# Cross attention of 32 samples: one reciprocal of four softmax sums, placed after the low parts of the sample in front

**Profile.** The page is one execution under the profiler, slowest core; times in us unless marked ns, Lnnn a source line. Parts: engine busy times, 40 slices in busy tenths (PEclk is TensorE's granted clock), DMA queues, the critical chain, the costliest instruction groups (busy, mean ns, idle before and its releaser), DMA issues.

```text
span 3097.8 us, 45959 instructions
## 1 busy us (share of the span) xinstructions
PE 2582.2 (83%) x18425; PEld 1875.7 (61%) x18425; DVE 1783.8 (58%) x4211; ACT 1041.5 (34%) x2389; POOL 517.6 (17%) x532
## 2 busy tenths in 40 slices
PE   6999898899999788886479959999964898986783
PEld 3666556544488677554368847878733777754542
DVE  4555434476511586738731136766577777769756
ACT  2333211133210133223411115554441556524344
POOL 3222200000031100002020023322201333311000
PEclk8989897899999787988689989999986999998786
DMA  3101000222120232000087621111002111100000
GB/s 120 27 22 27 8 27 1 87 68 71 59 74 28 76 116 70 1 3 0 2 343 259 241 80 55 55 47 47 29 0 103 56 61 63 48 31 3 4 0 14
DMA packets 46582, 187.83 MB, mean 61 GB/s; under 512 B 6401, under 2 KB 20129, under 8 KB 41761
## 3 DMA queue, kind: packets, MB, share of 16 engines
q1 hardware_dynamic: 44832, 180.70, 17.1%
q0 software_dynamic: 1536, 4.20, 0.4%
HBM read 174.61 MB, written 9.18 MB: 59 GB/s over the span
## 4 chain that ended last, share of the span: by engine, by line
PE 66%; DVE 19%; ACT 7%; issue 5%; POOL 2%; DMA 1%; DVEq 0%; SPq 0%; POOLq 0%; ACTq 0%
PE bank L522 54%; PE bank L2998 2%; PE bank L532 1%; ACT weights L3027 1%; PE bank L662 1%; PE bank L980 1%; PE bank L2044 1%; DVE L_xattn_scratch L1987 1%; DVE L_xattn_scratch L1985 1%; PE bank L1298 1%; PE bank L4055 1%; DVE stats L599 1%; PE bank L3186 1%; ACT L_xattn_scratch L1029 1%; DVE L_xattn_parts L3384 1%
## 5 line engine op out<-in xcount | busy, mean ns | idle before, releaser
L522 PE MATMUL bank<-L_xattn_parts 128*128 128x258 f32 (+1 forms) x2304 | 416.0, 335 | 28.4 <-DVE L_xattn_parts L3384 12.8
L522 PEld LDWEIGHTS bank<-L_xattn_parts 128*128 128x128 f32 x2304 | 344.8, 193 | 84.0 <-issue 43.0
L3125 POOL TENSOR_SCALAR weights<-weights,L_xattn_scratch 128x257 f32<-128x257 f32 x256 | 234.4, 934 | 487.9 <-DVE L_xattn_scratch L3068 487.9
L522 PE MATMUL bank<-L_ffn_scratch,weights 128*128 128x512 f32 (+2 forms) x548 | 233.3, 585 | 0.0
L522 PE MATMUL bank<-L_ffn_scratch 128*128 128x128 f32 (+4 forms) x1396 | 211.7, 306 | 11.7 <-DVE L_ffn_scratch L3648 10.7
L522 PEld LDWEIGHTS bank<-L_ffn_scratch 128*128 128x128 f32 (+3 forms) x1396 | 177.2, 184 | 39.9 <-issue 17.3
L3027 ACT ACTIVATE weights<-bank,L_xattn_scratch 128x257 f32<-128x257 f32 x256 | 118.2, 473 | 200.6 <-DVE L_xattn_scratch L3063 200.6
L522 PE MATMUL bank<-weights,L_xattn_scratch 128*128 128x512 f32 (+2 forms) x420 | 173.5, 560 | 13.9 <-DVE L_xattn_scratch L1181 10.8
L522 PEld LDWEIGHTS bank<-L_ffn_scratch,weights 128*128 128x128 f32 (+1 forms) x548 | 103.9, 199 | 128.9 <-issue 128.6
L522 PE MATMUL bank<-L_ffn_more_parts,L_ffn_parts 128*128 128x512 f32 x768 | 176.5, 392 | 0.0
L522 PE MATMUL bank<-L_xattn_scratch 128*128 128x64 f32 (+3 forms) x928 | 154.2, 320 | 25.3 <-ACT L_xattn_scratch L1035 16.5
(11 more groups left out here) (511 smaller groups left out, 4907.7 us busy)
## 6 DMA issues: line engine op xcount, KB each, us to landing
L_ffn_scratch<-in_s_Wgu SPq DMA_DIRECT2D x23, 2144.0 KB, 8.4
L_xattn_scratch<-in_ctx SPq DMA_DIRECT2D x54, 579.0 KB, 3.7
weights<-in_s_eW SPq DMA_DIRECT2D x32, 512.0 KB, 3.8
L_xattn_scratch<-in_ctx_twice SPq DMA_DIRECT2D x22, 579.0 KB, 3.8
XN<-in_s_eW SPq DMA_DIRECT2D x32, 256.0 KB, 2.7
L_xattn_scratch<-in_ctx SPq DMA_DIRECT2D x32, 193.0 KB, 2.4
weights<-in_ctx_twice SPq DMA_DIRECT2D x10, 579.0 KB, 3.8
weights<-in_ctx SPq DMA_DIRECT2D x10, 579.0 KB, 3.7
```

Of the source, the lines that this page charges most:

```text
L522: done = pe.e.matmul(out, lhsT=l, rhs=r, start=first and i == 0, stop=stop and i == n - 1)
L3125: g.e.tensor_scalar(p, p, total, None, ALU.mult).then_inc(*g.did("weights_divided"))
```

**Starting point.**

| | before |
|---|---|
| median of 3 runs | 3098.39 us (3092.77 to 3098.83) |
| the profiled execution: its time, its span | 3099.12 us, 3097.8 us |
| granted TensorE clock, mean share | 0.887 |
| PE busy over the span | 2582.2 us (83%) |
| DVE busy | 1783.8 us (58%) |
| ACT busy | 1041.5 us (34%) |
| POOL busy | 517.6 us (17%) |
| L3125, the division on GpSimd, 256 calls | 234.4 us, 934 ns each |

**Task.**

```python
def _L2_xattn_ref(x, context, Wq, Wk, Wv, Wo, bo):
    H, D = (16, 64)                 # L3: 16 heads of 16, with biases on q, k and v
    q, k, v = heads(x @ Wq), heads(context @ Wk), heads(context @ Wv)
    scores = jnp.einsum('bhid,bhjd->bhij', q, k) * D ** (-0.5)
    attn = jax.nn.softmax(scores, axis=-1)
    out = jnp.einsum('bhij,bhjd->bhid', attn, v)
    return out.transpose(0, 2, 1, 3).reshape(...) @ Wo + bo
x = x + _L2_xattn_ref(_layernorm(x), ctx_768, ...)
...
x = x + _L3_xattn_ref(_layernorm(x), ctx_768, ctx_768, ...)
```

**Change tried.** The eight pairs of single columns for maximum and sum become eight columns for the maxima and two tiles of four columns for the sums, one for even and one for odd samples. VectorE makes one reciprocal of four columns for each sample instead of four of one column. It waits for the sample's fourth exponential, and it stands behind the low parts of the sample in front (for sample 0, behind its maxima) instead of ahead of them. GpSimd's four divisions of a sample all wait for that one reciprocal.

```diff
@@ raw_memory
-    m.stat = [(c.tmp(1), c.tmp(1)) for _ in range(2 * RAW_R)]
+    m.most, m.totals = c.tmp(2 * RAW_R), [c.tmp(RAW_R) for _ in range(2)]
+    m.stat = [(m.most[:, i:i + 1], m.totals[i // RAW_R][:, i % RAW_R:i % RAW_R + 1]) for i in range(2 * RAW_R)]
@@ raw_dve, maxima(s)
-        for r in range(RAW_R):
-            i = RAW_R * s + r
-            total = m.stat[i % 8][1]
-            v.wait_ge(at("exponentials", i))
-            v.e.reciprocal(total, total).then_inc(*v.did("totals"))
+        if not s:
+            totals(s)
+
+    def totals(s):
+        total = m.totals[s % 2]
+        v.wait_ge(at("exponentials", RAW_R * s + RAW_R - 1))
+        v.e.reciprocal(total, total).then_inc(*v.did("totals"))
@@ raw_dve, end of weights_to_keys(s)
+        if s + 1 < NB:
+            totals(s + 1)
@@ raw_pool
-        g.wait_ge(c.at("totals", i))
+        g.wait_ge(c.at("totals", i // RAW_R))
```

**Effect.** The edit cost 1.0% of the run time.

| | before | after |
|---|---|---|
| median (runs) | 3095.66 us (4) | 3128.11 us (4) |
| range | 3092.77 to 3098.83 us | 3124.48 to 3130.35 us |
| ratio, 95% interval | | 1.0103 (1.0090 to 1.0115) |
| span of the profiled execution | 3097.8 us | 3129.1 us |
| POOL, the 256 divisions | 234.4 us, 934 ns each | 252.6 us, 1005 ns each |

The change made the kernel 1.0% slower, 32 us, three times the forecast 10 us (3108 us) and outside its range. The loss lies where the change acts. Measured from the first division of an attention to the first matmul of its last finish (L532), L2 took 369.5 us before (1856.90 to 2226.38) and 386.9 us after (1855.61 to 2242.49), L3 326.6 us (2399.77 to 2726.32) and 340.2 us (2414.61 to 2754.85): 17.4 and 13.7 us, together 31.1 of the span's 31.3 us.

What follows compares the result with a forecast made beforehand. TensorE was taken to bound the kernel where the change acts. Delays of 8 tiles at 0.85 us and 8 at 0.75 make 13 us, less 3, giving 3108 us, between 3099 and 3117; chance of slower 0.72.

Steps and rivals of the forecast that it cites:

- fewer reciprocals gain nothing: VectorE, per sample: three reciprocals fewer (about 0.5 us busy) let the low parts start no earlier and gain next to nothing.
- the late start itself: Attention tiles: the later division delays TensorE's transposes, losing about 0.85 us a tile in L2 and 0.75 us in L3.
- The step that failed first: Plain L2 sample: division follows the low parts and one 0.17 us reciprocal, running from near 2005.2 to near 2008.85.
- The step that failed second: Both attentions: 8 tiles of 0.85 and 8 of 0.75 make 13 us, less 3 for first/last tiles and absorbing waits.
- the 3 us that I took off for the tiles: Taken off the 13 us for first and last tiles and for later waits in a tile that absorb some delay.
- The strongest way to end otherwise: TensorE's later waits, in the query-turning step, swallow the delays: time stays at 3098 us; chance 0.22 for within 0.2%.

**Why the prediction was wrong.**

It named the right mechanism and side, and took its size at a third: 10 us against 32.

- Right: fewer reciprocals gain nothing. VectorE's low parts waited 0.32 us for ScalarE's copy before the change and wait 1.50 us for it after.
- Right, the main cause: GpSimd's division of the softmax weights, which only has to be done before TensorE's next transposes, starts behind the low parts and comes too late. TensorE's waits for it went from 1.4 to 23.4 us. With the old order on VectorE, and only the division made to wait for the low parts, the kernel took 3131.5 us against 3098.0 us before: the whole loss. With the one reciprocal of four columns in the old place it took 3104.6 us. So some 26 of the 32 us are the place (28 of the 31 us in the two attentions), and the grouping is the small part.
- Right in size: the late start itself. I forecast 0.85 us a tile of four samples in L2 and 0.75 in L3; with the division back at its old length (the second input of VectorE's subtractions taken from PSUM) it costs 0.93 (49.15 against 48.22 us a tile) and 0.76 us (42.08 against 41.32).
- The step that failed first, "the division starts near 2005.2 and ends near 2008.85": I took the division's 3.66 us from where it ran before. Moved, it runs beside VectorE's subtractions for keys and values, which read two SBUF tensors, and takes 4.39 us. With the second input of these in PSUM it took 3.65 us again, and a clean tile got 0.66 (L2) and 0.84 us (L3) shorter. Over 16 such tiles that is about 12 us, as much as I had for the whole.
- The step that failed second, the sum of one delay a tile, less 3 us "for first and last tiles": the last sample of each attention is missing from it. No scores of a following sample are left there to hide the division, so its delay of some 3.6 us is paid in full: 5.3 us in L2 (17.63 against 12.31 us from the products in front to the finish) and 3.8 us in L3 (15.97 against 12.15), 9.1 us. About 1.7 of L2's 5.3 us are the clock: after the wait, nine transposes took 2.18 us, where they took 1.20 in a plain sample, and the products 7.43 instead of 6.71.
- Sum: 16 tiles of 0.93 or 0.76 us are 13.5, the longer divisions about 12, the last samples 9: 34.6, against 31.1 us measured in the two attentions. The surplus is in the tiles, 25.5 us by this count and 22.0 measured: they are not all alike, and some ran at a lower clock before and after. So the 3 us that I took off for the tiles were about right.
- The strongest way to end otherwise, that later waits of a tile swallow the delay, did not happen: clean tiles are 1.6 us longer.

That the longer division also costs the whole kernel its 12 us isn't shown by a total time. Timed side by side, the kernel without that hold-up took 3135.2 us and the changed one 3130.0 us. In the profiles the two attentions got only 4.2 us shorter, since more of L3's tiles ran at a lower clock, and the stage between them, which no kernel changes, got 9 us longer, since TensorE ran a burst of it at 1.2 GHz. The cost is read from the clean tiles alone. The same swap in the kernel before, where the division isn't held up, made its attentions about 7 us longer; if that holds for the changed kernel too, they gained some 11 us, near the 12.

**What to carry to other kernels.**

An engine that idles most of the time can still have a deadline. Before its work is moved later, measure from its end to the consumer's start, in the tightest sample (2.1 us here, and the division moved by 3.5) and in the last one, where nothing follows to hide behind. And price the moved work at its new neighbours: two inputs from SBUF on VectorE beside GpSimd are a reason to expect it longer than in the row you read.

**What the runs showed of the hardware.**

- A GpSimd multiplication over 128x257 f32, usually 0.93 us, took 1.66 us in the plain sample of L2 while VectorE subtracted one SBUF tensor from another; the last of VectorE's four such instructions grew too, from 0.42 to 0.59 us. With one of the inputs of the same subtractions in PSUM, four multiplications took 3.65 us and that last subtraction 0.41 us.
- Kernels that differ in one stage can get another clock in a later one with the same work: in both profiles of the kernel without the hold-up, a TensorE burst some 80 us behind the attention was granted 0.50 where the kernels before and after had 0.84, and the stage took 195.0 instead of 186.0 us. TensorE's busy share in the 10 us just ahead of it was about the same, 6 of 10 us. Why the clock came out otherwise isn't settled by these runs.
